# Attention scores: full-height products with padded query tiles, replaced by products of 32 rows from one query tile

**Profile.** The page is one execution under the profiler, slowest core; times in us unless marked ns, Lnnn a source line. Parts: engine busy times, 40 slices in busy tenths (PEclk is TensorE's granted clock), DMA queues, the critical chain, the costliest instruction groups (busy, mean ns, idle before and its releaser), DMA issues.

```text
span 86.7 us, 1958 instructions; the slowest of 8 cores (85.6 to 86.7 us)
## 1 busy us (share of the span) xinstructions
PE 69.3 (80%) x654; PEld 54.9 (63%) x654; DVE 66.8 (77%) x247; ACT 55.5 (64%) x142; POOL 31.3 (36%) x44
## 2 busy tenths in 40 slices
PE   0008999699996499959889956899999899959990
PEld 0008778473373085638769615899989789949870
DVE  3775338765999699998786774765989999999960
ACT  6007851867559999976733952588699469868600
POOL 7020033339957003700952083004515705514500
PEclk9999999999999999995555597556999999999999
DMA  0889999999999810000000000000000000000001
GB/s 1 134 217 326 298 321 350 293 378 316 334 351 333 272 28 0 0 4 0 0 8 0 0 0 0 0 0 0 8 0 0 0 0 8 27 4 8 0 4 30
DMA packets 2905, 8.78 MB, mean 101 GB/s; under 512 B 592, under 2 KB 976, under 8 KB 2640
## 3 DMA queue, kind: packets, MB, share of 16 engines
q1 hardware_dynamic: 2896, 8.67, 32.4%
HBM read 8.54 MB, written 0.13 MB: 100 GB/s over the span
## 4 chain that ended last, share of the span: by engine, by line
PE 54%; DVE 17%; ACT 9%; issue 7%; DMA 5%; POOL 3%; SPq 1%; DVEq 0%
DMA sml_sb<-in_smls 5%; PE bank L791 5%; PE bank L808 5%; PE bank L793 4%; PE bank L792 4%; ACT probs L437 4%; PE bank L688 4%; PE bank L810 4%; PE bank L809 4%; DVE negs L1078 3%; PE bank L757 3%; POOL rstd L298 3%; PE bank L701 3%; PE bank L750 2%; ACT pT_high L443 2%
## 5 line engine op out<-in xcount | busy, mean ns | idle before, releaser
L329 POOL TENSOR_TENSOR hide_low<-hide,hide_high 128x512 bf16<-128x512 f32 x8 | 9.3, 1167 | 13.1 <-ACT hide_high L498 9.7
L791 PE MATMUL bank<-hT_high,w_high 128*128 128x128 bf16 x64 | 13.0, 237 | 0.0
L792 PE MATMUL bank<-hT_low,w_high 128*128 128x128 bf16 x64 | 13.0, 237 | 0.0
L793 PE MATMUL bank<-hT_high,w_low 128*128 128x128 bf16 x64 | 13.0, 237 | 0.0
L298 POOL TENSOR_TENSOR rstd<-var,neghalf 128x1 f32<-128x1 f32 x10 | 5.8, 583 | 19.1 <-DVE var L1024 19.1
L808 PE MATMUL bank<-w_high,hide_high 128*128 128x128 bf16 x64 | 11.5, 219 | 1.4 <-issue 1.2
L498 ACT ACTIVATE hide_high<-hide 128x512 bf16<-128x512 f32 x16 | 9.9, 626 | 3.8 <-DVE hide L1205 3.1
L437 ACT ACTIVATE probs<-negs,negmax 128x128 f32<-128x128 f32 x32 | 10.2, 391 | 2.5 <-DVE negmax L1078 2.5
L810 PE MATMUL bank<-w_high,hide_low 128*128 128x128 bf16 x64 | 11.5, 219 | 0.0
L809 PE MATMUL bank<-w_low,hide_high 128*128 128x128 bf16 x64 | 11.5, 219 | 0.0
L315 POOL TENSOR_TENSOR w_low<-w_sb,w_high 128x512 bf16<-128x512 f32 x8 | 9.0, 1158 | 6.0 <-ACT w_high L416 6.0
(11 more groups left out here) (195 smaller groups left out, 184.6 us busy)
## 6 DMA issues: line engine op xcount, KB each, us to landing
w_sb<-in_experts SPq DMA_DIRECT2D x8, 512.0 KB, 15.0
bias_sb<-in_bias SPq DMA_DIRECT2D x2, 1024.0 KB, 12.3
mat_sb<-in_mats SPq DMA_DIRECT2D x1, 640.0 KB, 6.9
mat_sb<-in_mats SPq DMA_DIRECT2D x1, 580.0 KB, 20.3
mat_sb<-in_mats SPq DMA_DIRECT2D x1, 256.0 KB, 4.4
x_sb<-in_xT SPq DMA_DIRECT2D x1, 256.0 KB, 5.1
sml_sb<-in_smls SPq DMA_DIRECT2D x1, 192.0 KB, 19.9
sml_sb<-in_smls SPq DMA_DIRECT2D x1, 168.0 KB, 4.6
```

What stands on the lines that cost most here:

```text
L329: pool.tensor_tensor(hide_low[:, slot, :], hide[:, slot, :], hide_high[:, slot, :], ALU.subtract).then_inc(s_low_pool, 1)
L791: pe.matmul(bank[:, col], w1_high[:, e, col], hT_high[:, b, :], start=True, stop=False)
L792: pe.matmul(bank[:, col], w1_high[:, e, col], hT_low[:, b, :], start=False, stop=False)
L793: ins = pe.matmul(bank[:, col], w1_low[:, e, col], hT_high[:, b, :], start=False, stop=True)
```

**Timings so far.**

- time, median of 3 runs: 89.76 us
- span of the profiled execution, slowest core: 86.7 us (85.6 to 86.7 us over the cores)
- TensorE busy: 69.3 us (80%)
- VectorE busy: 66.8 us (77%)
- ScalarE busy: 55.5 us (64%)
- GpSimd busy: 31.3 us (36%)
- chain that ended last: PE 54%, DVE 17%, ACT 9%, issue 7%, DMA 5%
- the 16 score products (two instructions a step): 9.7 us busy, 688 ns each

**Computes.**

```python
x = _ln(src) * (1.0 + scale) + shift
q = (x @ Wq + bq).reshape(B, S, 16, 8).transpose(0, 2, 1, 3)
k = (x @ Wk + bk).reshape(B, S, 16, 8).transpose(0, 2, 1, 3)
v = (x @ Wv + bv).reshape(B, S, 16, 8).transpose(0, 2, 1, 3)
scores = jnp.einsum('bhqd,bhkd->bhqk', q / math.sqrt(8), k) + attention_bias
scores = jnp.where(src_mask, -jnp.inf, scores)
probs = jax.nn.softmax(scores, axis=-1)
ctx = jnp.einsum('bhqk,bhkd->bhqd', probs, v)
```

**Patch.** The query tile `q_g` (four padded tiles for each sequence, zeroed at the start by GpSimd) gives way to `q_sb`, one tile for each sequence, which ScalarE writes in one instruction of 128 partitions instead of four of 32. The score product of group g reads only partitions 32g to 32g + 31 of `q_sb` and `k_bd`. The mask product becomes a function of its own. At the start TensorE does masks 0, 1 and 2, then score products 0, 1 and 2, and only then turns the second sequence; later masks 5 and 6 stand in a row ahead of scores 5 and 6. The turned second sequence lands in P[7] instead of P[2].

```diff
@@ -141,7 +141,7 @@
         x2T = sb("x2T", [128, NB, S])
-        q_g = sb("q_g", [128, NB, GROUPS, S])
+        q_sb = sb("q_sb", [128, NB, S])
         k_bd = sb("k_bd", [128, NB, HG, S])
@@ -181,6 +181,7 @@
         CHAIN = (P[5], P[6])
+        X2 = (P[1], P[7])
@@ -286,7 +286,6 @@
             pool.memset(neghalf[:, :], -0.5).then_inc(p_warm, 1)
-            pool.memset(q_g[:, :, :, :], 0.0).then_inc(p_zero, 1)
             pool.memset(v_low[:, :, :, HD:HD + 1], 0.0).then_inc(p_ones, 1)
@@ -418,11 +417,8 @@
                 act.wait_ge(p_bq, 1)
-                act.wait_ge(p_zero, 1)
-                for g in range(GROUPS):
-                    rows = slice(g * GR, (g + 1) * GR)
-                    act.activation(q_g[rows, b, g, :], Q[b][rows, 0:S], ACT.Identity, scale=QSCALE, bias=bq_scaled[rows, :]
-                                   ).then_inc(s_qT, 1)
+                act.activation(q_sb[:, b, :], Q[b][:, 0:S], ACT.Identity, scale=QSCALE, bias=bq_scaled[:, :]
+                               ).then_inc(s_qT, 1)
@@ -647,7 +643,9 @@
                 pe.wait_ge(s_n2, b + 1)
-                pe.transpose(P[1 + b][:, 0:S], nrm2[:, b, :], ident).then_inc(s_tr2, 1)
+                if b == 1:
+                    pe.wait_ge(p_ada_sb, 2)
+                pe.transpose(X2[b][:, 0:S], nrm2[:, b, :], ident).then_inc(s_tr2, 1)
@@ -671,11 +669,11 @@
-            def scores(s):
+            def masks(s):
                 b, g = divmod(s, GROUPS)
                 if s < UP_BANKS:
-                    pe.wait_ge((p_bo_sb, s_x2, s_x2)[s], (1, 1, 2)[s])
+                    pe.wait_ge((p_bo_sb, s_x2, p_wcomb_sb)[s], 1)
                 else:
@@ -683,9 +681,14 @@
                           maskneg[:, b * S:(b + 1) * S].unsqueeze(1).to_broadcast([128, HG, S]), start=True, stop=False)
-                pe.wait_ge(s_qT, s + 1)
+
+            def scores(s):
+
+                b, g = divmod(s, GROUPS)
+                rows = slice(g * GR, (g + 1) * GR)
+                pe.wait_ge(s_qT, b + 1)
                 pe.wait_ge(s_kbd, b + 1)
-                pe.matmul(score_bank(s)[:, :], q_g[:, b, g, :], k_bd[:, b, :, :].rearrange("p j k -> p (j k)"),
+                pe.matmul(score_bank(s)[:, :], q_sb[rows, b, :], k_bd[rows, b, :, :].rearrange("p j k -> p (j k)"),
                           start=False, stop=True).then_inc(s_score, 1)
@@ -694,7 +697,7 @@
                 elif s == 0:
-                    pe.wait_ge(s_qT, GROUPS)
+                    pe.wait_ge(s_qT, 1)
                 else:
@@ -736,7 +739,7 @@
                 elif f == 1:
-                    pe.wait_ge(s_qT, NB * GROUPS)
+                    pe.wait_ge(s_qT, NB)
                 else:
@@ -819,23 +822,31 @@
             project_vr(0)
+            masks(0)
+            masks(1)
+            masks(2)
             scores(0)
-            turn_normed(1)
             scores(1)
             scores(2)
+            turn_normed(1)
+            masks(3)
             scores(3)
             project_qk(1)
             project_vr(1)
             transposes(0)
             transposes(1)
+            masks(4)
             scores(4)
             transposes(2)
             context(0)
             transposes(3)
             context(1)
+            masks(5)
+            masks(6)
             scores(5)
             scores(6)
             context(2)
+            masks(7)
             scores(7)
@@ -1008,7 +1019,7 @@
                 dve.wait_ge(p_ada_sb, 2)
-                dve.tensor_scalar(x2T[:, b, :], P[1 + b][:, 0:S], ada[:, 0, b:b + 1], ada[:, 1, b:b + 1], ALU.mult, ALU.add
+                dve.tensor_scalar(x2T[:, b, :], X2[b][:, 0:S], ada[:, 0, b:b + 1], ada[:, 1, b:b + 1], ALU.mult, ALU.add
                                   ).then_inc(s_x2, 1)
```

More of the change, by code:

```diff
@@ L206, in build @@
         p_warm, p_ones, p_bf, p_mask, p_hid1 = [sem(n) for n in ("p_warm", "p_ones", "p_bf", "p_mask", "p_hid1")]
-        p_zero = sem("p_zero")
         p_dve, p_ang, p_trig, p_sin = sem("p_dve"), sem("p_ang"), sem("p_trig"), sem("p_sin")
```

**Outcome.** Run time went up by 5.7%.

The changed kernel takes 95.81 us (median of 4 runs, 94.88, 95.34, 96.28 and 97.14) against 89.86 us before (4 runs, 89.49 to 90.61), 6 us more. The ratio is 1.057, with a 95% interval of 1.0494 to 1.0645.

A forecast was written before the change was run, and what follows sets the result against it. No engine alone was taken to bound the kernel between 19 and 36 us; VectorE's inputs counted. Of 0.8 us gained 0.15 remained, ScalarE's share and overlapping products 5 and 6 added 0.2: 89.76 - 0.35 = 89.4 us, range 88.3 to 90.8.

The forecast's parts named there:

- The step that failed: Score products on TensorE: cutting them to 32 rows leaves their length, two instructions taking 1.02 us at the fast clock.
- The count of columns and passes: Score products on TensorE: columns and passes stay the same, so 32 rows do not shorten a product.
- The rival named: First three products do not overlap at the slow clock: turn 2.3 us late, VectorE 1.7, 90.6 us; slower by over 0.5%: 0.27.
- the half that was assumed: First three score products: their separate row strips overlap by half, bringing the turn about 1.3 us later with two more masks.
- ScalarE's part: Query copies: one of about 0.37 us replaces four of 1.50, about 1.1 us less, bringing the low parts 0.8 us forward.
- VectorE's delay: VectorE waits in modulated(1) for the turn, 1.3 us later; about 0.65 us is hidden, leaving it 0.7 us late at 25 us.
- the sum of waits: VectorE's inputs between 19 and 36 us: of 0.8 us gained some 0.15 is left, plus 0.2 from ScalarE and overlapping products.

**Why the prediction was wrong.**

It forecast 89.4 us, a little faster, and the kernel took 95.81 us against 89.86 before, 1.057 times the time by the faster runs.

**The main cause is the height of the products.** With score products of 32 rows in its list TensorE loses the fast clock, or reaches it later, for a time that differs from core to core, and all else on it then runs at 1.2 GHz too. With 128 rows put back in the last five of the eight products the kernel took 89.75 us; with 128 rows in all of them 90.28 us (such products sum the heads of several groups, so these kernels give the time and not the score). With 32 rows and the old order of masks, turn and products it took 99.60 us, and with 128 rows in that order 89.62 us: the same instructions in the same order, 10 us apart by the height alone. With 64 rows in the last five it took 90.49 to 93.57 us. At the slow level a product lasts 2.07 us instead of 1.02 and eight transposes 1.91 us instead of 1.11; with 32 rows in the old order all eight cores ran the first four products at 2.07 us each, and with 128 rows all eight ran the third and fourth at 1.02. The Trainium skill, "TensorE: Matmul & The Clock Gate", section "What's actually happening", states that the clock starts throttled and that activity releases it. The traces agree on the start: before the change the first score product took 2.07 us on the profiled core. But one core with 32-row products in its list was busy without a gap from 24 to 46 us and stayed at the slow level all the same, so TensorE's busy time alone does not tell which level it is at.

**The step that failed:** "32 rows do not shorten it, two instructions take 1.02 us (0.86 in a stream) at the fast clock". The count of columns and passes was nearly right: a single product took 2.07 us at the slow level with 32 and with 128 rows, and at the fast one 1.12 us against 1.02. What failed is that the fast clock was carried over from a kernel whose products had all 128 rows. Nothing in the sum let it change, and the range ended at 90.8 us. What came in its place is a loss of 5 to 6 us from stretches at the slow level, as the runs with the height put back show.

**The rival named was not the one that came.** It was that the three first products would not overlap, with 90.6 us. They did overlap, and better than the half that was assumed: six instructions took 1.52 us on one core and 2.08 us on another where all six ran at the slow level, the time of a single product. The Trainium skill, "TensorE: Matmul & The Clock Gate", section "Measured speedup vs the span model", gives 3.07 times for four row tiles. The traces agree in kind, with three products in 2.08 us where one alone takes 2.07. With 32 rows the new order, which lets them overlap, took 1.057 times the time before where the old one took 1.115: it is worth some 5 us there and softened the loss.

**ScalarE's part was right in size.** One query copy takes 0.35 us in place of four in 1.50 us. With the height and the order as before the attention stretch was 1.1 us shorter on the median core; in the time 0.3 us was left of it (ratio 0.9963, interval 0.9920 to 1.0005), which is not clear of noise.

**VectorE's delay was overestimated.** The turn of the second sequence was to come 1.3 us later and to leave VectorE 0.7 us late at 25 us. Counted from the first mask, as medians of the cores, the turn came 0.7 us later (3.40 us after it, 2.66 before) and VectorE's maxima behind the two casts 0.2 us later (6.00 against 5.82): three overlapped products took little longer than one, and the casts were shorter (1.09 us for two on the profiled core, 1.45 before). With 128 rows everywhere, so without overlap, things went nearly as the rival had them: the turn came 2.1 us later (forecast 2.3) and the maxima 1.5 us later (forecast 1.7), and the new order cost about 0.7 us, 1.0041 times the time before against 0.9963 in the old order (forecast 0.8). So the sum of waits held roughly; the clock, which stood in no term of it, decided.

**The idle time of TensorE was a false trail.** The 1.74 us of idle time before the fourth mask looks like the reason for the fall at 24.5 us. The kernel with 128 rows in the last five products has the same 1.74 us and took 89.75 us; the one with 32 rows, the old order and no idle time there took 99.60 us. Seven products of full height that nobody reads in the gap did help (89.36 to 91.65 us), and six of eight cores fell to the slow level later, at about 31 us, ahead of the 32-row products of steps 5 and 6. Whether they helped by their height or by filling the gap is not shown.

**What stays open.** How the height acts on the clock, and why the cores of one run differ so much, no run shows. With 128 rows throughout TensorE kept the fast clock across the 1.74 us; whether the idle time takes part in the fall where narrow products stand before it is open. Heights other than 32, 64 and 128 rows were not tried. The fixed cost of a narrow product, 0.29 us at the fast level, was not measured alone in its effect on the time; on the one core that was at the fast clock from 26 to 39 us with all products narrow the span was 84.7 us, against a median of 86.1 us before, so it does not show as a loss.

**What to carry to other kernels.**

Zero rows that pad a product are not only waste: in this kernel they cost no time at equal columns, and with them TensorE kept the fast clock where it lost it without. Cut the height only where several row strips (32 rows of the array each) really run side by side, and keep most of the work between them full height; even so, three products side by side gained nothing here that shows in the time (1.0031 times the time before, against 1.0041 with 128 rows in them too). If a kernel with narrow products is slow, first look at the durations of operations that the change did not touch. Judge such a change by putting the height back and leaving the rest, which takes one line: the result is then not the one wanted, but the time tells.

**What the runs showed of the hardware that was not expected.**

- Height counts for the clock. At equal instructions and order the time was 89.62 us with 128 rows and 99.60 us with 32; 64 rows in the last five of eight products took 90.49 to 93.57 us, between 128 rows there (89.75 us) and 32 rows (95.81 us).
- The loss reaches past the narrow products: in the changed kernel the stretch from the first feed-forward bias to the first expert product, which holds none, took 18.2 us instead of 16.4.
- The granted clock can read 1.00 while products run at 1.2 GHz (2.07 us for a product of 128 or of 32 rows, where they take 1.02 and 1.12 at 2.4 GHz; on one core from 19 to 46 us). The duration of a known operation is the safer sign.
- Going from a full-height mask product through a lone narrow product to the next full-height operation takes 1.36 us at the fast level and 1.07 us where all are full height. The Trainium skill, "TensorEngine Tiling (Array Packing)", section "Key Properties", states that a change of the tiling mode drains TensorE. The 0.29 us agree with that, though no run tells a drain from another fixed cost.
- Rows 0 to 31, 32 to 63 and 64 to 95 of the array ran three fp32 products of 512 columns in 2.08 us at the slow level, where one alone takes 2.07 us.
